# Blank rows of the slot table written from SBUF, and outputs of blank slots dropped by their index

### What is the reference?

```python
x = x + _layernorm(attention(_layernorm(x)))
xf = _layernorm(x)
cap = int(1.25 * N * K / E)                     # 1280 slots for each of E = 32 experts
dest = jnp.where(pos < cap, fe * cap + pos, E * cap)
buf_tok = jnp.full((E * cap + 1,), N).at[dest].set(tok)[:-1]      # token of a slot; N: blank
buf_w = jnp.zeros((E * cap + 1,)).at[dest].set(w.reshape(-1))[:-1]
xe = xp[buf_tok].reshape(E, cap, DIM)
h = silu(einsum('ecd,edh->ech', xe, w1)) * einsum('ecd,edh->ech', xe, w3)
out = einsum('ech,ehd->ecd', h, w2) * buf_w.reshape(E, cap, 1)
y = zeros((N + 1, DIM)).at[buf_tok].add(out.reshape(E * cap, DIM))[:N]
z = silu(xf @ sw1) * (xf @ sw3) @ sw2
x = x + _layernorm(y + z)
```

### What was edited?

The source of a clear is one blank row per SBUF partition, loaded in the prologue and repeated ten times by a step of zero, instead of a DRAM array of 1280 rows. All blank rows carry the index 1048576; the scatter with addition bounds its index at 8191 and leaves out what lies above. `y_d` has no rows behind those of the tokens, so the prologue no longer writes zeros to them, and SyncE doesn't wait for these writes. The tile of zeros is half as wide, and the matmul that reads it is issued in two halves.

```diff
-    ZW = 512
+    ZW = 256
-    y_d = dram("y_d", [NT + CAP, D], F32)
+    y_d = dram("y_d", [NT, D], F32)
+        blank_row = sb("blank_row", [P, ROW], F32)
...
-                (cst[:, :], consts),
+                (cst[:, :], consts), (blank_row[:, :], blank),
...
-            sp.wait_ge(s_zero, 1)
-            dump = y_d[NT:NT + CAP, :].rearrange("(n p r) d -> n p (r d)", p=P, r=ZW // D)
-            for n in range(dump.shape[0]):
-                sp.dma_start(dump[n, :, :], zero[:, :]).then_inc(s_dump, 16)
...
-            sp.wait_ge(s_dump, 16 * dump.shape[0])
...
-                            sp.dma_start(xe_d[e * CAP:(e + 1) * CAP, :].rearrange("(p s) r -> p (s r)", p=P),
-                                         blank.rearrange("(p s) r -> p (s r)", p=P)).then_inc(s_clear, 16)
+                            sp.dma_start(xe_d[e * CAP:(e + 1) * CAP, :].rearrange("(p s) r -> p s r", p=P),
+                                         blank_row[:, :].unsqueeze(1).to_broadcast([P, ST, ROW])).then_inc(s_clear, 16)
...
-                                            eo[buf][:, t, :], None, bounds_check=NT + CAP - 1, oob_is_err=True,
+                                            eo[buf][:, t, :], None, bounds_check=NT - 1, oob_is_err=False,
...
-            dve.wait_ge(s_load, 16 * 8)
+            dve.wait_ge(s_load, 16 * 9)
...
-                nc.tensor.matmul(bank[7][:, :], zero[:, 0:P], zero[:, 0:H], start=True, stop=True, skip_group_check=True)
+                for z in range(0, H, ZW):
+                    nc.tensor.matmul(bank[7][:, z:z + ZW], zero[:, 0:P], zero[:, :], start=True, stop=True, skip_group_check=True)
...
-    blank = np.zeros((1280, 289), np.int32)
-    blank[:, 256] = 8192 + np.arange(1280)
+    blank = np.zeros((128, 289), np.int32)
+    blank[:, 256] = 1 << 20
```

More of the change, by code:

```diff
@@ L190, in build_program @@
         bank = [ctx.enter_context(nc.psum_tensor(f"bank{i}", [P, 512], F32)) for i in range(8)]
-        s_load, s_loada, s_dump, s_pos, s_ext, s_toep, s_tl, s_clear = (sem(n) for n in ("s_load", "s_loada", "s_dump", "s_pos", "s_ext", "s_toep", "s_tl", "s_clear"))
+        s_load, s_loada, s_pos, s_ext, s_toep, s_tl, s_clear = (sem(n) for n in ("s_load", "s_loada", "s_pos", "s_ext", "s_toep", "s_tl", "s_clear"))
         s_dve, s_act, s_pe, s_zero = sem("s_dve"), sem("s_act"), sem("s_pe"), sem("s_zero")
@@ L1258, in _ @@
             pe.wait_ge(s_dve, 8)
-            pe.wait_ge(s_load, 16 * 8)
+            pe.wait_ge(s_load, 16 * 9)
             pe.wait_ge(s_loada, 16 * 9)
```

### What did one profiled run look like?

How to read it: one execution, slowest core, us unless ns; L and a number is a source line. 1 busy time by engine, 2 the same in 40 slices (tenths; PEclk the granted TensorE clock), 3 DMA queues, 4 the chain that set the end, 5 groups by cost and what they waited for, 6 DMA issues and landing times. The chain is left out here.

```text
span 2049.7 us, 31606 instructions
## 1 busy us (share of the span) xinstructions
PE 1623.1 (79%) x11452; PEld 1500.0 (73%) x11452; DVE 1106.1 (54%) x3175; ACT 1021.8 (50%) x1872; POOL 1024.3 (50%) x741
## 2 busy tenths in 40 slices
PE   4777859983177989994259999999999999999900
PEld 3666747773156777773259999999999999999900
DVE  4635515677344753676524445555555555555556
ACT  2454415555144654664234455555555655555533
POOL 1523301377645531188740026666666666666644
PEclk9888979995578999996579999999999999999955
DMA  4587852455322122353233358778888788877764
GB/s 140 192 267 239 292 198 83 135 173 181 110 78 94 72 78 67 118 172 123 90 130 113 111 163 162 159 157 162 181 169 162 159 161 168 174 161 159 125 174 173
DMA packets 174121, 308.77 MB, mean 151 GB/s; under 512 B 20425, under 2 KB 121718, under 8 KB 172944
## 3 DMA queue, kind: packets, MB, share of 16 engines
q1 hardware_dynamic: 109056, 216.54, 33.2%
q0 software_dynamic: 62976, 88.23, 22.9%
q10 hardware_dynamic: 1936, 2.00, 0.3%
HBM read 183.60 MB, written 178.85 MB: 177 GB/s over the span
## 5 line engine op out<-in xcount | busy, mean ns | idle before, releaser
L572 POOL DMA_INDIRECT y_d<-eo,sx x320 | 503.0, 1572 | 394.8 <-ACT eo L795 218.3
L1275 PE MATMUL bank<-eh,wh 128*128 128x256 f32 x1536 | 446.1, 290 | 0.0
L1277 PE MATMUL bank<-eh,wl 128*128 128x256 f32 x1536 | 430.3, 280 | 0.0
L1276 PE MATMUL bank<-el,wh 128*128 128x256 f32 x1536 | 429.8, 280 | 0.0
L467 POOL DMA_INDIRECT xe_d<-row,dsti x256 | 268.9, 1050 | 88.2 <-issue 81.1
L1276 PEld LDWEIGHTS bank<-el,wh 128*128 128x128 f32 x1536 | 289.8, 189 | 0.0
L1275 PEld LDWEIGHTS bank<-eh,wh 128*128 128x128 f32 x1536 | 289.7, 189 | 0.0
L1277 PEld LDWEIGHTS bank<-eh,wl 128*128 128x128 f32 x1536 | 289.1, 188 | 0.0
L1201 DVE TENSOR_TENSOR hf<-bank,sa 128x512 f32<-128x512 f32 x192 | 132.6, 691 | 198.1 <-ACT sa L770 198.1
L770 ACT ACTIVATE sa<-bank 128x512 f32<-128x512 f32 x192 | 114.8, 598 | 230.3 <-PE bank L1277 230.3
L1276 PE MATMUL bank<-wl,hh 128*128 128x256 f32 x768 | 217.3, 283 | 0.0
(11 more groups left out here) (220 smaller groups left out, 3475.5 us busy)
## 6 DMA issues: line engine op xcount, KB each, us to landing
xe_d<-in_blank SPq DMA_DIRECT2D x32, 1445.0 KB, 15.9
xg<-xe_d SPq DMA_DIRECT2D x160, 289.0 KB, 3.2
wld<-in_w SPq DMA_DIRECT2D x96, 256.0 KB, 5.1
xa<-in_x SPq DMA_DIRECT2D x16, 512.0 KB, 3.8
xh_d<-xh SPq DMA_DIRECT2D x16, 512.0 KB, 3.5
xl_d<-xl SPq DMA_DIRECT2D x16, 512.0 KB, 3.0
xh<-xh_d POOLq DMA_DIRECT2D x16, 512.0 KB, 4.0
xl<-xl_d POOLq DMA_DIRECT2D x16, 512.0 KB, 4.8
```

Source lines behind the costliest of these rows:

```text
L572: pool.indirect_dma_start(y_d, bass.IndirectOffsetOnAxis(ap=sx[buf][:, t, 0:1], axis=0), eo[buf][:, t, :], None, bounds_check=NT + CAP - 1 ...
L1275: nc.tensor.matmul(dst_, ah, bh, start=start, stop=False, **kw)
L1276: nc.tensor.matmul(dst_, ah, bl, start=False, stop=False, **kw)
L1277: return nc.tensor.matmul(dst_, al, bh, start=False, stop=stop, **kw)
```

### What were the times without the change?

| what | value |
|---|---|
| time, median of 3 runs | 2046.82 us (2045.17 to 2047.56) |
| profiled execution: its time, its span | 2051.52 us, 2049.7 us |
| PE (TensorE matmul) busy | 1623.1 us, 79% of the span |
| DVE (VectorE) busy | 1106.1 us, 54% |
| ACT (ScalarE) busy | 1021.8 us, 50% |
| POOL (GpSimd) busy | 1024.3 us, 50% |
| DMA moved | 308.77 MB, mean 151 GB/s |
| HBM read, written | 183.60 MB, 178.85 MB |

### What happened to the run time?

New time over old: 1.0237, so slower.

The kernel became slower: 2096.55 us median (2093.82 to 2101.97, 4 runs) against 2047.19 us of the kernel before (2045.17 to 2054.92, 4 runs), a ratio of 1.0237 with a 95% interval of 1.0203 to 1.0272. The profiled execution has a span of 2096.5 us, 46.8 us more than the 2049.7 us of before.

What follows compares the result with a forecast made beforehand. In the first half's first attention pass the DMA engines were taken as close to a limit, 83% busy at 269 GB/s. Terms: 2046.8 + 2 - 6 - 2 = 2041 us, range 2008 to 2064.

Steps and rivals of the forecast that it cites:

- The clears: First half's first attention pass: each of 32 clears keeps roughly 4.5 us of the DMA engines; +2 us in all.
- the two waits from which the price of the clears was read: First half's first pass: DVE waits 90.7 us in all for x tiles, PE 21.9 us once at the pass's end.
- GpSimd's loads between smaller packets: End of that pass: 512 KB loads, 12.7 us each, get between clears sooner; 6 us off PE's 21.9 us wait.
- The writes of zeros dropped from the prologue: Prologue: 1.31 MB fewer writes, about 4 us of the engines, of which 2 us are taken as gain.
- The dropped outputs: They act where PE is busy throughout, so they change nothing.
- The way to the other side: Clears: fixed time per 1156 B packet, 6 us a clear, 48 us more, about half exposed: 2070 us; slower 0.28.

### Why was the prediction wrong?

**The clears: wrong, and the main cause of the loss.** A clear is SyncE's write of blank rows over the 1280 slots of one expert; pass a of the first half of the tokens sends 32 of them, and pass b follows. The prediction held that a clear of 1445 KB keeps its 4.5 us of the DMA engines when its few large packets become 1280 row packets of 1156 B, since a stretch of pass b, where such rows are scattered by GpSimd, showed the same 326 GB/s at full share as the stretch of the clears (324). It put the clears at +2 us. By an estimate from the DMA queue's rows, a clear went from 4.7 to 7.3 us, 32 x 2.67 = 85 us of the engines, and pass b started 41.8 us later (at 325.2 us instead of 283.4). With the clears alone put back to copies from DRAM, the kernel took 2046.43 us, a ratio of 1.0012 (0.9995 to 1.0030), so the clears are all of the loss.

What makes a clear slow is that its packets are short and also start off a boundary in DRAM: a row of 1156 B starts at multiples of 4 B. With packets of 1024 B at multiples of 1024 B the kernel took 2025.88 us; with exactly these packets 132 B later it took 2130.76 us, and a packet 94 ns instead of 48. Shifted by 64 B they took 55 ns, and the kernel 2041.18 us. Twice the length at row starts, 2312 B, made the cost small: 2034.94 us. The kernel before had starts at multiples of 32 B only, but in packets of 46240 B, at 50 ns for 1000 B. Reading from SBUF was no part of the loss: the aligned packets and those of 2312 B come from SBUF too, and with the same row packets read from DRAM the kernel took 2143.68 us. Why such a write costs more on the way into DRAM no trace here shows.

The step that failed is the transfer of a rate from one stretch to another, which made the +2 us of the clears out of what came out as 41.8 us. In pass b the DMA engines were busy for 53% of the time, and the scatter is only part of its traffic. From 420 to 500 us of the kernel before, the scatter's queue q0 had 8.52 MB in 31.3% of the engines and q1 4.72 MB, mostly 1 KB rows of tables with a pitch of 1024 B, in 18.4%. Those rows of the DMA queues, before, 420 to 500 us (packets, MB, share of 16 engines):

```profile
q0 software_dynamic: 2704, 8.52, 31.3%
q1 hardware_dynamic: 4752, 4.72, 18.4%
```

So the rate was one of aligned rows and of scattered rows at half load, and neither is a run of unaligned rows that keeps all 16 engines busy. The packets of q0, with GpSimd's two loads among them, are 3151 B long on average, so the row doesn't show the scatter as packets of 1156 B either.

One of the two waits from which the price of the clears was read was misread. Of DVE's 90.7 us for the next x tile, 34.7 are one wait at the start of the second half, where no clears run; among the clears it waited 56.0 us, and 91.2 in the kernel after. That growth of 35.2 us, with 8.3 us more of PE's wait at the end of pass a, is the later start of pass b.

**GpSimd's loads between smaller packets, 6 us: the mechanism held, the gain did not come.** At the end of pass a GpSimd loads two tiles of 512 KB for pass b. The forecast took 12.7 us for such a load, which is the median of one load behind the last clears (21.5 us) and one in pass b, behind none (4.0). At the end of the pass, where PE waited for GpSimd, the two landed in 21.5 and 29.8 us: the second was issued at 253.1 us and landed at 282.9, and PE started at 283.4. In the kernel after they landed in 10.9 and 13.6 us. But PE's wait there grew from 21.9 to 30.2 us, because SyncE had become the last to arrive. Its rows for the clears, with the length of one issue in ns (min/median/max), show why, in the kernel before and then in the kernel after:

```profile
L347 SPq DMA_DIRECT2D xe_d<-in_blank x32: 494/597/1561, 69.4 to 245.1; - x32
```

```profile
L342 SPq DMA_DIRECT2D xe_d<-blank_row x32: 525/3728/10603, 69.5 to 318.5; - x32
```

Before, one issue took 597 ns (median) and the last started at 245.1 us; now it is 3728 ns and 318.5 us. So SyncE, which feeds the queue, is held in its issues, up to 10.6 us in one, and comes late to the meeting of the engines. Where the clears are fast the gain does come: with packets of 1024 B at multiples of 1024 B the two loads landed in 7.7 and 8.8 us, and PE waited 11.9 us.

**The writes of zeros dropped from the prologue, 2 us: missed.** SyncE's wait for its small write behind the dropped zeros fell from 5.9 to 2.9 us, but DVE arrived last at the end of the prologue as before. The first matmul after it is the one that clears a bank; the row of the tile of zeros in the kernel after:

```profile
L1323 PE MATMUL bank<-zero x8: 634/634/766, 29.4 to 609.6; 128*128 128x256 f32 x8
```

It starts at 29.4 us, and at 29.3 before.

**The dropped outputs, nothing: right.** The scatter queue's share of the engines fell from 22.9 to 16.9% of the span, and PE was busy throughout the expert stage in both kernels.

**The way to the other side** had the right place and direction: a fixed time on top of each row packet, a clear of 6 us, half of the 48 us exposed, 2070 us. A clear took 7.3 us instead of 6, and pass b started 41.8 us later for 85 us more of the engines, which is that half. But the time on top is not one of every small packet: packets of 1024 B, which are shorter, took 48 ns at multiples of 1024 B and 94 ns 132 B later. The range ended below the time.

### What carries over to other kernels?

Before a long DRAM to DRAM copy is replaced by a broadcast from SBUF, look at what its packets become: bytes stay the same, but here row packets of 1156 B cost 92 ns where aligned ones of 1024 B cost 48, and a table that is only cleared can be written as a flat array in aligned packets whatever its row length (2025.88 us, 0.9% below the kernel before). If the place can't be chosen, make the packets longer; two rows were enough here. Price a transfer from rows of the same kind at the same load, one queue at a time, and not from the mean rate of a stretch; and of a median over few transfers, look at the one that ends the wait (21.5 us here, where the median said 12.7).

### What did the runs show of the hardware?

- The time of a write to DRAM depended on where its packets start: for 1024 B from SBUF 48 ns at multiples of 1024 B, 55 ns 64 B later, 94 ns 132 B later, worked out from the queue's rows. The Trainium skill's page "DMA: Bandwidth & Descriptors" (section "How a descriptor splits into AXI transactions") counts transactions by boundaries of 256 B. Worked out from it, an estimate: 34 beats instead of 32 for the shift of 64 B and 37 for that of 132 B, or 51 and 56 ns. The first is near what the trace has; at 132 B the trace has 94 ns, and the measurement decides.
- The same page (section "Specifications") gives 512 B as the least transfer for full rate. Both packets here are above it, and aligned ones of 1024 B ran at 380 GB/s, rows of 1156 B at 230 GB/s; the measurement decides.
- Aligned clears from 64 partitions stand at 203 to 210 GB/s, those of four rows at much the same (201 to 207 in most full slices), and aligned ones from 128 partitions at 380.
- The aligned clears gain more than their engine time tells: 4.3 us against 4.7 is 32 x 0.4 = 13 us, but pass b starts 25 us earlier. Of these, 14.6 us are DVE's waits for x tiles among the clears (41.4 us instead of 56.0), and 10.0 PE's wait at the end of the pass (11.9 instead of 21.9), where GpSimd's loads landed in 7.7 and 8.8 us instead of 21.5 and 29.8.
